# The q/k stack of a two-layer transformer kernel, rows ordered by dimension and then by term

**Profiler page.** The page is one execution under the profiler, slowest core; times in us unless marked ns, Lnnn a source line. Parts: engine busy times, 40 slices in busy tenths (PEclk is TensorE's granted clock), DMA queues, the critical chain, the costliest instruction groups (busy, mean ns, idle before and its releaser), DMA issues.

```text
span 1685.8 us, 26950 instructions
## 1 busy us (share of the span) xinstructions
PE 1541.5 (91%) x10398; PEld 800.2 (47%) x10398; DVE 1196.2 (71%) x2674; ACT 801.4 (48%) x1548; POOL 238.8 (14%) x196
## 2 busy tenths in 40 slices
PE   2787898998999999997989989899999999999997
PEld 1444444563446544554435644445445464446443
DVE  7855876767776777777767677676677778776881
ACT  1112454445554655543445355244555645563665
POOL 5211201003021202013011011110110122021000
PEclk9787999999999999997999999999999999999999
DMA  5336015060154206160420621502406060607000
GB/s 170 35 41 76 2 20 57 2 69 8 19 60 50 28 2 76 25 103 2 46 31 2 66 62 21 56 1 27 50 2 77 10 68 2 76 2 101 2 1 27
DMA packets 44095, 66.28 MB, mean 39 GB/s; under 512 B 7328, under 2 KB 18880, under 8 KB 43968
## 3 DMA queue, kind: packets, MB, share of 16 engines
q1 hardware_dynamic: 40800, 63.77, 29.7%
q10 hardware_dynamic: 3168, 0.79, 0.3%
HBM read 9.23 MB, written 4.19 MB: 8 GB/s over the span
## 4 chain that ended last, share of the span: by engine, by line
PE 77%; DVE 13%; DMA 3%; ACT 3%; issue 2%; SPq 1%; POOL 0%; DVEq 0%; ACTq 0%; POOLq 0%
PE WB L994 23%; PE O L1139 16%; PE ST L1119 14%; PE WB L1094 14%; PE ST L1122 3%; DMA QS<-nmT 3%; PE WB L1097 3%; DVE mxa L925 3%; DVE rope_b L815 2%; ACT PT L683 2%; PE WB L1147 2%; DVE mxb L925 1%; DVE WB L818 1%; DVE proj L819 1%; PE WB L1019 1%
## 5 line engine op out<-in xcount | busy, mean ns | idle before, releaser
L683 ACT ACTIVATE PT<-ST 128x512 f32<-128x512 f32 (+1 forms) x1216 | 624.9, 578 | 531.9 <-PE ST L1122 378.7
L925 DVE TENSOR_REDUCE mxa<-WB 128x1 f32<-128x512 f32 (+3 forms) x864 | 535.5, 664 | 127.9 <-PE WB L1094 64.9
L1119 PE MATMUL ST<-QS,KS 99*128 99x512 bf16 (+3 forms) x1536 | 430.1, 335 | 39.3 <-DMA QS<-nmT 24.9
L1094 PE MATMUL WB<-KS,QS 96*128 96x512 bf16 (+3 forms) x1536 | 444.2, 334 | 22.3 <-DVE proj L819 11.3
L1139 PE MATMUL O<-PT,Vaug 128*17 128x512 f32 (+3 forms) x3072 | 323.9, 496 | 5.4 <-ACT PT L683 3.0
L1094 PEld LDWEIGHTS WB<-KS,QS 96*128 96x128 bf16 x1536 | 146.2, 99 | 263.4 <-DVE mxa L925 93.3
L1119 PEld LDWEIGHTS ST<-QS,KS 99*128 99x128 bf16 x1536 | 148.5, 99 | 230.2 <-ACT PT L683 102.2
L925 DVE TENSOR_REDUCE mxb<-WB 128x1 f32<-128x384 f32 (+3 forms) x352 | 210.4, 635 | 21.0 <-PE WB L1097 19.5
L1097 PE MATMUL WB<-negmask,identb 128*128 128x128 bf16 x1024 | 201.6, 223 | 0.0
L1122 PE MATMUL ST<-negmaskT,identb 128*128 128x128 bf16 x1024 | 199.4, 223 | 0.0
L580 POOL TENSOR_TENSOR proj<-proj,parts 128x512 f32<-128x512 f32 x64 | 74.1, 1161 | 558.9 <-ACT parts L643 558.5
(11 more groups left out here) (140 smaller groups left out, 1354.0 us busy)
## 6 DMA issues: line engine op xcount, KB each, us to landing
QS<-parts SPq DMA_DIRECT2D x96, 256.0 KB, 9.2
KS<-parts SPq DMA_DIRECT2D x96, 256.0 KB, 9.3
x<-in_x SPq DMA_DIRECT2D x4, 1024.0 KB, 5.7
out<-x SPq DMA_DIRECT2D x8, 512.0 KB, 9.0
QS<-nmT ACTq DMA_DIRECT2D x32, 24.0 KB
w_q<-in_w_q SPq DMA_DIRECT2D x2, 256.0 KB, 6.2
w_k<-in_w_k SPq DMA_DIRECT2D x2, 256.0 KB, 6.2
cos<-in_cos SPq DMA_DIRECT2D x1, 512.0 KB, 5.2
```

The costliest lines, as they stand in the source:

```text
L683: act.activation(PT[:, q % PT_SLOTS, j:j + n, 0:wd], src, ACT.Exp, scale=float(SCALE[STAGES[k][1]])).then_inc(exp_done.sem, 1)
L925: dve.tensor_reduce(dst, bank, AX.X, ALU.max).then_inc(emptied, 1)
L1094: mm = pe.matmul(bank[:, q * wd:(q + 1) * wd], QS[0:KR, h + qb * P:h + (qb + 1) * P], KS[0:KR, h + seg * BANK:h + seg * BANK + wd], start= ...
L1119: mm = pe.matmul(ST[:, o + i * wd:o + (i + 1) * wd], KS[0:KM, h + kb * P:h + (kb + 1) * P], QS[0:KM, h + q0:h + q0 + wd], start=True, stop ...
```

**Old kernel.**

| | us |
|---|---|
| median of 3 runs | 1692.64 (1692.15 to 1694.42) |
| the profiled execution | 1687.55 |
| its span, first to last instruction | 1685.8 |
| TensorE busy in it | 1541.5 (91%) |
| VectorE / ScalarE / GpSimd busy | 1196.2 / 801.4 / 238.8 |
| mean granted TensorE clock, share of full | 0.963 |

**Task.**

```python
Q = Q * cos + _rotate_half(Q) * sin           # layer 0; layer 1 has no rotation
scores = jnp.einsum('bhqd,bhkd->bhqk', Q, K) / scale
attn = jax.nn.softmax(jnp.where(causal, scores, -inf), axis=-1)
out = jnp.einsum('bhqk,bhkd->bhqd', attn, V)
x = x + attention(xn) + ffn(xn)
```

**Modification.** Row t of a stack was term x 16 + dimension; now it is dimension x 6 + term, for QS and KS alike, so the sum over rows has the same addends. A DMA that wrote 16 neighbouring partitions now writes every sixth of partitions 0 to 95. Its size, its pieces of 2048 bytes and its source are unchanged. Besides, the planner's cost of a stack goes from 28000 to 15000 ns, which makes it lay out another order on every engine but SP. The line numbers of the kernel after are higher by one or two.

```diff
+STACK_NS = 15000
...
-            job("sp", ("stack", k, ot), 28000, at(0.2) if ot == 0 else at(0.7),
+            job("sp", ("stack", k, ot), STACK_NS, at(0.2) if ot == 0 else at(0.7),
                 [("pool", ("third", k, 4 * ot + 3))] + gone, 3000.0)
...
-                        sp.dma_start(stack[term * DH:(term + 1) * DH, ot * HC * T:(ot + 1) * HC * T],
+
+                        sp.dma_start(stack[term:KR:len(Q_PARTS), ot * HC * T:(ot + 1) * HC * T],
                                      parts[:, which[term], kind, :]).then_inc(turn.sem, 16)
```

**Outcome.** New time over old: 0.9831, so faster.

| us | before | after |
|---|---|---|
| median | 1693.05 (1692.15 to 1696.79, 6 runs) | 1665.18 (1659.46 to 1671.14, 6 runs) |
| ratio after to before | | 0.9831, interval 0.9804 to 0.9857 |
| the profiled execution / its span | 1687.55 / 1685.8 | 1659.46 / 1657.7 |
| mean granted TensorE clock | 0.963 | 0.969 |

The gain is 27.9 us by the medians and 28.1 by the two profiled executions: forecast were 17.4, in a range that holds the result. The runs of the kernel after spread more than those of the one before and follow the clock: the one granted 0.969 took 1659.46, the one granted 0.959 took 1671.14.

What follows compares the result with a forecast made beforehand. TensorE, busy 91% of the span, was taken as the bound, so gains come from its idle time and clock. Terms -4 - 8.7 - 8.7 + 4 = -17.4 us on the median 1692.64 gave 1675.2, range 1659 to 1695.

Steps and rivals of the forecast that it cites:

- What bounds the kernel: Whole kernel: TensorE, busy 91% of the span; it idled 22.3 us before four groups' scores, their small maxima DMAs meeting stacks.
- The stack: Copy of parts into QS or KS: 203 GB/s instead of 114, usable after 19.2 us instead of 31.3.
- The start: Stage 0 up to rows(0,0): maxima begin at 90.0 with no counted wait, interleaving returns a quarter of 16 us: -4.
- The send of (0,0): Maxima DMA of group (0,0): stack (0,1), issued earlier, has landed before it; 5.84 us idle and 2.9 half clock go: -8.7.
- The three other sends: Maxima DMAs of groups (0,2), (3,2), (4,2): still meet a stack, excess scaled by 0.56, half clock left: -8.7.
- The rival in which the sends go free: Stack usable after 12.4 us, three late collisions cost nothing, nor the clock behind them: -31.3, 1661.3; chance 0.15.
- The order elsewhere: Stage 4: long tail of maxima and projections moves from group 2 to group 1, costing idle and clock: +4.
- The rival that was to be slower: Stack gets no faster; max(0,0) waits 12.5 us, no collision goes, new order costs 4: +11.4, 1704; chance 0.09.

**Why the prediction was right, and where it was short.**

**What bounds the kernel** was right: TensorE, and four sends behind stacks. Cutting three of the sixteen stacks alone brought 1.6% of the 1.7 to 2.0%.

**The stack** was sized by a mean of two far bounds, 203 GB/s and 19.2 us. It measured 215 and 17.4. The estimate from the Trainium skill's formula (SBUF — State Buffer, "Door 1: The DMA port swizzle") in the paragraph beside it, 228 GB/s and 17.5 us, came nearer; the fall to 148 GB/s with every third partition supports what it was built on, the number of partitions on the fullest port. That the sum took a mean between two far rows and landed this near is luck in part. One step of the reading was weak: a DMA share of 1.08 was to show that the four lanes don't hold the stack back. They don't, but with two lanes the same 113 GB/s show a share of 0.64, so the share couldn't tell.

**The start**, -4, measured -4.7: no wait for the stack, and a clock of 0.94 instead of 0.85. How much of it is the order's isn't shown. In this order and with no wait there, three profiled executions gained 4.1 to 5.2 (after twice, every second). But the old order gained too: 1.4 with the stride alone, 3.9 with the stride and two lanes, and 1.8 and 1.4 in the two experiments that kept the slow stack at the start.

**The send of (0,0)**, -8.7, measured -7.9, by the predicted steps: stack (0,1) first issued at 123.26 (forecast 121), so landed at some 140.7 (140), the send at 142.06 (142). But the experiment without the order gained the same, so the earlier release, on which that step was built, wasn't needed.

**The three other sends** are the step that was mis-sized: -8.7 forecast, -6.2 - 5.0 - 8.7 = -19.9 measured, a miss of 11.2 us where the whole sum missed 10.7. Their place was right: they come 6.6 to 8.0 us into a stack. Two assumptions on their cost failed. The excess over 2.83 was to shrink by the factor of the stack, 0.56; it shrank to 2.24, 2.87 and 2.25 us, factors of 0.37, 0.42 and 0.32, and what TensorE idles before the first scores fell from 16.43 to 3.94 and not to 7.7. That is 3.8 us. And the half clock behind them was left as it was, with 6.2 us named as the bound; 19.9 less the 12.5 of idle time is 7.4 us that came back beside it. From send to send 5.8 of these are busy time, where the clock rose, and some 1.5 are idle time further on. (3,2) has the least of it, 0.5 us of busy time at a clock of 0.97; in the second profiled execution of after this stretch too was granted 1.00 and gained 6.7 instead of 5.0. The rival in which the sends go free, 1661.3, was the better forecast though its condition, the rate of the loads, is not met: the sends collide still, at a length that is covered.

**The order elsewhere**, +4, measured +2.3 at its place, +4.0 in the second execution: the tail moved to (4,1) as read from the order. Against the stride alone it costs 5.2 and 6.9 there. The two tails moved further apart than was reckoned: the long one was granted 0.66 (0.86 in the short one before), the shrunk one 1.00 with 2.0 us idle (0.97 and 8.2). What the order gives at the start and takes in stage 4 cancels within what the runs can tell.

**The rival that was to be slower** had the right wait (11.09 us for 12.5) and the wrong bill. For this order with the slow stack it gave 1704, and 1791 was measured. The step that failed is the claim that outside stage 0 nothing meets a stack early: it looked at TensorE's reads of QS and KS and not at ScalarE's writes to the parts that a stack still reads. In after these waits cost little, 7.2 us of ScalarE, because the stack takes 17.4 us for the 18 that the planner was told. With the splits laid later, and so without the long tail in stage 4, the wait of 11.1 at the start costs at most 5.6 us in all, where the rival's remaining terms gave 7.4.

**Left open:** what sets the length of a send. It doesn't go by the rate of the stack: in after the excess fell by more than the rate rose (0.32 to 0.42 where 114 by 215 is 0.53), with every third partition by less (8.44 to 8.65 us are an excess of 0.80 to 0.93 where 114 by 148 is 0.77). That packets of four DMAs stand ahead of the small one would fit the two kernels that shortened it, but no run measured the queue by itself.

**What to carry to other kernels.**

A transfer that nobody waits for can still cost what is queued behind it: look for small DMAs whose landing time jumps while a large one is in flight, and price the idle time with the clock behind it. Such a send has to become only as short as the work that covers it, whether by a faster large transfer or by fewer in flight. A planner's cost that is too low turns into waits on every engine that reuses the source of the transfer, so look for those before trusting a shorter figure.

**What the hardware showed.**

- The rate of an SBUF to SBUF copy with 16 destination partitions, four DMAs in flight, was 114 GB/s with these neighbouring, 148 with every third (first terms), 215 to 219 with every second or every sixth.
- With neighbouring partitions two DMAs in flight moved 113 GB/s at a DMA share of 0.64, four 114 at 1.08: part of what counts as a busy DMA engine is waiting. With every sixth partition two moved 173 (cost 28000, two lanes, 72 to 84), four 215.
- A DMA of 24 KB on ScalarE's queue, 2.83 us with no stack in flight, took 8.85 to 9.91 beside four slow ones of 256 KB (before), 4.52 to 6.35 beside two of these, 5.07 to 5.70 beside four of the fast ones (after).
- From one send to the next, some 55 to 63 us, TensorE was granted 0.95 to 0.97 where it had idled 4.88 to 5.95 us before the first scores (before), 1.00, 0.97 and 1.00 where it had idled 1.10, 1.72 and 1.12 (after), and 1.00 three times where it hadn't (three short stacks).
